# Six expert quarters and the second linear attention computed feature-major

## The chip, the cores and the metric

The kernel is one program on one core of a Trainium2 chip. Its metric is the device time of one execution in microseconds (us). The profile comes from one execution; it records every instruction of the engines TensorE (PE, with weight loads as PEld), VectorE (DVE), ScalarE (ACT), GpSimd (POOL) and SyncE (SP), and all transfers.

## The reference

Two layers of a graph transformer work on 128 nodes with 768 features in f32. Each layer adds a graph branch and a linear-attention branch to x, and then a feed-forward branch with experts. Two parts matter here. The first layer's feed-forward picks two of four experts for the whole input:

```python
_ACTS = [_gelu, jax.nn.silu, _mish, _gelu]
h = jnp.einsum('bld,edh->belh', x, w1) + b1[None, :, None, :]     # 768 -> 1536
h = jnp.stack([_ACTS[i](h[:, i]) for i in range(e)], axis=1)
out = jnp.einsum('belh,ehd->beld', h, w2) + b2[None, :, None, :]  # 1536 -> 768
y = jnp.einsum('be,beld->bld', gate, out) + x
```

The second layer's linear attention has 12 heads of 64 features:

```python
kv = jnp.einsum('bhnd,bhne->bhde', k, v) * SCALE
gq, gkv = _gelu(q), _gelu(kv)
out = jnp.einsum('bhtd,bhde->bhte', gq, gkv)
out = out.transpose(0, 2, 1, 3).reshape(b, n, c)
return out @ w_proj + b_proj
```

## The kernel before

Weights come in chunks of 768 rows by 384 columns (1152 KB) through `ring`, a buffer of eight slots. SyncE loads a slot again when the semaphore `units_done` says that its chunk was used. TensorE multiplies by `ring_unit` and `unit` (line 229): the activations, turned so that features lie on the partitions (`nodT`), are the stationary operand in six blocks of 128 columns, and the chunk is the moving operand, 384 columns wide. Each f32 product leaves two records in the profile, a transpose or a bf16 product one. The result in a bank of PSUM (B[0] to B[7]) is node-major: 128 nodes by 384 features.

**The experts.** The 1536 inner features of each of the two chosen experts are cut into quarters of 384. `QUARTERS` gives the order of (expert, quarter): (0,0), (1,0), (0,1), (0,2), (0,3), (1,1), (1,2), (1,3). For each:

- `up(i)` on TensorE: six products of 384 columns into B[i % 4], then the bias as one bf16 product of 96 rows by 384 columns (line 475), which signals `up_done`. From i = 4 on it waits until VectorE has read the bank (`act_ready`). The quarters 0 and 1 take their weights from a slot chosen at run time (line 463).
- `quarter(i)` on ScalarE: four operations (lines 762 to 766) that prepare the activation, then `soft_ready`.
- VectorE: six operations (lines 1091 to 1098). The last one writes `act_s`, a buffer of two quarters in `mix[:, 0, :]`, and signals `act_ready`.
- `turn(i)` on TensorE: three transposes (line 209) of the quarter into B[4 + i % 2], signal `act_tr`.
- `turned(i)` on ScalarE: a copy (line 771) into `heT[s]`, which lies in `zh` for the first expert and in `mix[:, 1:3]` for the second, signal `heT_saved`.
- `down(s, g)` on TensorE: two chunks by six blocks of `heT` into B[6] and B[7], where all parts of the output accumulate.

TensorE's order is written out by hand: up(0), up(1), the bias of the output (line 498), up(2), turn(0), up(3), turn(1), up(4), up(5), turn(2), up(6), turn(3), down(0,0), turn(4), up(7), turn(5), down(0,1), turn(6), turn(7), down(1,0), down(1,1). The next stage begins with a normalisation on VectorE (line 871).

**The linear attention of the second layer.** TensorE computes the six blocks of k and v (line 574). ScalarE applies gelu and writes the block-diagonal result to `zh[:, 0]` (line 815). TensorE multiplies (line 588) the turned queries `xnT` (stationary) by these blocks (moving) into B[6] and B[7], node-major. ScalarE copies both halves to `zh[:, 1]` (`lin1_saved`), TensorE turns them (line 209) into B[4] and B[5], and ScalarE copies these to `blk[:, 2048:]` (`lin1T_saved`). Then come the projection's two chunks, `l1(8)` and `l1(9)`, with that as stationary operand. Ahead of the second half of `l1(9)`, `alpha_turn(1)` (line 544) turns the weights of the graph attention. VectorE works on those meanwhile (lines 1132 to 1152) with an exponent on ScalarE (line 826), which stands behind the copies in ScalarE's order. After line 604 comes the last normalisation, and then the second layer's experts (lines 618 and 629).

Of the kernel before, what the change touches and what calls it, by code (L numbers as in the profile page):

```python
# [6 lines left out]
P = 128  # L7
D = 768
HALF = D // 2
KT = D // P  # L10
# [5 lines left out]
SLOTS = 8  # L16
# [25 lines left out]
QUARTERS = [(0, 0), (1, 0), (0, 1), (0, 2), (0, 3), (1, 1), (1, 2), (1, 3)]  # L42
# [14 lines left out]
def gps_kernel(nc, x, src, dst, edge, w_edge, be_row, chunks, moe_w, bias_rows, gate_b2, cols, vecs,  # L57
               cst, sel, out):
    f32, bf16, i32 = mybir.dt.float32, mybir.dt.bfloat16, mybir.dt.int32
    ALU, ACT, AX = mybir.AluOpType, mybir.ActivationFunctionType, mybir.AxisListType.X  # L60
    ctx = ExitStack()
    with ctx:
        sems = {}

        def S(name):
            if name not in sems:
                sems[name] = ctx.enter_context(nc.semaphore(name))
            return sems[name]
# [5 lines left out]
        ring = sb("ring", [P, SLOTS, CH])  # L74
# [5 lines left out]
        nodT = sb("nodT", [P, KT, P])  # L80
# [3 lines left out]
        zh = sb("zh", [P, 2, D])  # L84
        mix = sb("mix", [P, 3, D])
        blk = sb("blk", [P, 3072])
# [3 lines left out]
        btab = sb("btab", [96, 3 * D], bf16)  # L90
# [16 lines left out]
        par = sb("par", [P, 3, TOP_K])  # L107
        eidx = sb("eidx", [1, 8], mybir.dt.uint32)
        selx = sb("selx", [96, TOP_K * P], bf16)
# [8 lines left out]
        xnT = xnt[:, 0:D].rearrange("p (k n) -> p k n", k=KT)  # L118
# [14 lines left out]
        B = [ctx.enter_context(nc.psum_tensor(f"B{i}", [P, 512], f32)) for i in range(8)]  # L133
# [69 lines left out]
        def _(pe):  # L203
            mm = nc.tensor.matmul

            def transposes(src_tiles, bank, rows=P):

                for i, t in enumerate(src_tiles):
                    last = nc.tensor.transpose(bank[0:rows, i * P:(i + 1) * P], t, ident)  # L209
                return last  # L210

            def tiles(row, half, n=3, w=P):
                return [row[:, (half * n + i) * w:(half * n + i + 1) * w] for i in range(n)]
# [12 lines left out]
            def unit(bank, lhsT, chunk, start=False, stop=True, ks=WHOLE):  # L226

                for k in ks:
                    last = mm(bank[:, 0:HALF], lhsT[:, k, :], chunk[:, k * HALF:(k + 1) * HALF],  # L229
                              start=start and k == 0, stop=stop and k == KT - 1)  # L230
                return last
# [23 lines left out]
            for o, a, b in ((0, 2, 1), (P, 1, 0)):  # L255
                for t in range(ET):
                    last = mm(B[5][:, o:o + P], ohb[:, a, t, :], ohb[:, b, t, :], start=t == 0, stop=t == ET - 1)  # L257
# [7 lines left out]
            for k in range(2):  # L265
                for t in range(ET):
                    last = mm(B[4][:, k * P:(k + 1) * P], edg[:, t, k * P:(k + 1) * P], ohd32[:, t, :],  # L267
                              start=t == 0, stop=t == ET - 1)
# [7 lines left out]
            for f in range(KT):  # L276
                o = B[f // 3][:, f % 3 * P:(f % 3 + 1) * P]
# [9 lines left out]
            with pe.Fori(0, L_GNN) as l:  # L287
# [26 lines left out]
                c = C_LOOP + 4  # L314
# [134 lines left out]
            def up(i):  # L449

                s, q = QUARTERS[i]
                bank = B[i % 4]
                if i >= 4:
                    pe.wait_ge(S("act_ready"), i - 3)
                if q == 0:
                    for e in range(E_FFN if s == 0 else 0):
                        pe.wait_ge(S(f"slot{(R_FFN + e) % SLOTS}"), 16 * ((R_FFN + e) // SLOTS + 1))
                    for k in range(KT):
                        if i == 0 and k == 1:
                            pe.wait_ge(S("choice_ready"), 1)  # L460
                            mm(B[3][:, 0:4], con[0:1, K_ONE:K_ONE + P], choice0,
                               start=True, stop=True).then_inc(S("choice_done"), 1)
                        last = mm(  # L463
                           bank[:, 0:HALF], nodT[:, k, :],
                           ring[:, bass.ds(mine[s] + R_FFN % SLOTS, 1), k * HALF:(k + 1) * HALF]
                           .rearrange("p a n -> p (a n)"), start=k == 0, stop=False)
                    if s == 1:
                        last.then_inc(S("units_done"), E_FFN)
                else:
                    c = R_EXP + FFN_ORDER.index((s, q))  # L470
                    pe.wait_ge(S(f"slot{c % SLOTS}"), 16 * (c // SLOTS + 1))
                    unit(bank, nodT, ring[:, c % SLOTS, :], start=True, stop=False).then_inc(S("units_done"), 1)
                if i == 0:
                    pe.wait_ge(S("selx_ready"), 1)
                mm(bank[:, 0:HALF], selx[:, s * P:(s + 1) * P], btab[:, D + q * HALF:D + (q + 1) * HALF],
                   start=False, stop=True).then_inc(S("up_done"), 1)

            def turn(i):
                pe.wait_ge(S("act_ready"), i + 1)
                if i >= 2:  # L480
                    pe.wait_ge(S("heT_saved"), i - 1)
                transposes([act_s[:, i % 2, j * P:(j + 1) * P] for j in range(3)], B[4 + i % 2]).then_inc(S("act_tr"), 1)

            def down(s, g):
                for h in range(2):
                    c = R_EXP + FFN_ORDER.index((s, 4 + 2 * g + h))
                    pe.wait_ge(S("heT_saved"), QUARTERS.index((s, 2 * g + 1)) + 1)
                    ring_unit(c, c // SLOTS, B[6 + h], heT[s][:, 6 * g:6 * g + 6, :], stop=s == 1 and g == 1)

            pe.wait_ge(S("routed"), 1)  # L490
# [11 lines left out]
            turn(1)  # L502
            up(4)
            up(5)
            turn(2)
            up(6)
            turn(3)
            down(0, 0)
            turn(4)
            up(7)  # L510
            turn(5)
            down(0, 1)
            turn(6)
            turn(7)
            down(1, 0)
            down(1, 1)

# [66 lines left out]
            for h in range(2):  # L584
                pe.wait_ge(S("kv1_saved"), h + 1)
                for i in range(3):
                    g = 3 * h + i
                    last = mm(B[6 + h][:, i * P:(i + 1) * P], xnT[:, g, :], zh[:, 0, g * P:(g + 1) * P],
                              start=True, stop=True)
                last.then_inc(S("lin1_done"), 1)  # L590
            for h in range(2):
                pe.wait_ge(S("lin1_saved"), h + 1)
                transposes(tiles(zh[:, 1, :], h), B[4 + h]).then_inc(S("lin1_tr"), 1)
            l1T = blk[:, 2048:2048 + D].rearrange("p (k n) -> p k n", k=KT)
            pe.wait_ge(S("lin1T_saved"), 1)
            l1(8, B[0], l1T, stop=False, ks=FRONT)
# [60 lines left out]
        def _(act):  # L657
# [14 lines left out]
            def save(out_ap, in_ap, name):  # L672
                A(out_ap, in_ap, ACT.Copy).then_inc(S(name), 1)

            def h3(bank):
                return bank[:, 0:HALF]
# [91 lines left out]
            def turned(i):  # L768
                s, q = QUARTERS[i]
                act.wait_ge(S("act_tr"), i + 1)  # L770
                A(heT[s][:, q // 2, q % 2 * HALF:(q % 2 + 1) * HALF], h3(B[4 + i % 2]), ACT.Copy).then_inc(S("heT_saved"), 1)
# [2 lines left out]
            quarter(1)  # L774
            for i in range(2, 8):
                quarter(i)
                turned(i - 2)
            turned(6)
            turned(7)

            root(6)
            root(7)
# [32 lines left out]
                    last = A(dstk, srck, ACT.Gelu, scale=DM ** -0.5)  # L815
                last.then_inc(S("kv1_saved"), 1)
            act.wait_ge(S("lin1_done"), 1)
            save(zh[:, 1, 0:HALF], h3(B[6]), "lin1_saved")
            act.wait_ge(S("lin1_done"), 2)
            save(zh[:, 1, HALF:D], h3(B[7]), "lin1_saved")  # L820
            act.wait_ge(S("lin1_tr"), 1)
            save(blk[:, 2048:2048 + HALF], h3(B[4]), "lin1T_saved")
            act.wait_ge(S("lin1_tr"), 2)
            save(blk[:, 2048 + HALF:2048 + D], h3(B[5]), "lin1T_saved")
            act.wait_ge(S("gat_logit"), 2)
            A(blk[:, P:2 * P], blk[:, P:2 * P], ACT.Exp).then_inc(S("gat_exp"), 1)
            root(8)
# [16 lines left out]
        def _(dve):  # L844
# [16 lines left out]
            def h3(bank):  # L861
                return bank[:, 0:HALF]
# [220 lines left out]
            vv = agg[:, :, :].rearrange("p k n -> p (k n)")[:, 0:HALF]  # L1083
            den = agg[:, :, :].rearrange("p k n -> p (k n)")[:, HALF:D]
            rcp = ept[:, 0:HALF]
            act_s = mix[:, 0, :].rearrange("p (b n) -> p b n", b=2)
            for i, (s, q) in enumerate(QUARTERS):
                b = buf[:, i % 2]
                dve.wait_ge(S("soft_ready"), i + 1)

                link(V.tensor_tensor(vv, b[:, 2, :], b[:, 3, :], ALU.mult))
                link(V.tensor_scalar(den, vv, oh[:, s, 2:3], par[:, 0, s:s + 1], ALU.mult, ALU.add))
                link(V.reciprocal(rcp, den))  # L1093
                link(V.scalar_tensor_tensor(rcp, vv, par[:, 0, s:s + 1], rcp, ALU.subtract, ALU.mult))
                link(V.scalar_tensor_tensor(rcp, rcp, par[:, 1, s:s + 1], h3(B[i % 4]), ALU.mult, ALU.mult))
                if i >= 2:
                    dve.wait_ge(S("act_tr"), i - 1)
                V.scalar_tensor_tensor(act_s[:, i % 2, :], b[:, 1, :], par[:, 2, s:s + 1], rcp, ALU.mult,
                                       ALU.add).then_inc(S("act_ready"), 1)


# [203 lines left out]
```

## Time and profile before

| | us |
|---|---|
| median of 3 runs | 363.94 |
| lowest and highest run | 363.13, 365.5 |
| span of the profiled execution, first to last instruction | 361.4 |

The page of the profile gives each engine's busy time first, then the chain of work that ended last, and the costliest groups. In the table by stages the columns are: stretch, its length, the engines' busy times with their instructions, TensorE's granted clock, the share and the rate of the transfers. TensorE's records overlap, since their durations run to the modelled end; the pace is read from the chain, where each piece counts once.

### The profile page before, as it was taken

Reading aid. Unit: us, or ns where it says so; the run is one execution under the profiler, and the core shown is the slowest. Engines: PE = TensorE matmul, PEld = TensorE weight load, DVE = VectorE, ACT = ScalarE, POOL = GpSimd, SP = SyncE. Lnnn points to the kernel's source line nnn. Section 1 sums busy time; section 2 is a strip of 40 time slices with the busy share of each in tenths; the row PEclk is TensorE's granted clock in tenths of the full one; section 3 lists DMA queues with packets and bytes.
Section 4 is the critical chain, followed back from the end, with each engine's and each line's share of the span. In section 5 each row is a group of like instructions: output and inputs, shape, how many; then the busy total and the mean of one; then the engine's idle time right before and its main releaser. Section 6 shows DMA issues by size and latency. Waiting matters only on the chain.

```text
span 361.4 us, 3473 instructions
## 1 busy us (share of the span) xinstructions
PE 337.8 (93%) x1314; PEld 213.0 (59%) x1314; DVE 136.3 (38%) x255; ACT 71.9 (20%) x136; POOL 4.3 (1%) x9
## 2 busy tenths in 40 slices
PE   1999999999999999999996999999984999999796
PEld 1587656665665565567764555656643566575373
DVE  2840204102320325814404389999015131051323
ACT  2200002000100012213111435522201212124311
POOL 0000000000000001000000100000000000000000
PEclk9999999999999999999998799999996999999899
DMA  8999998868785877777994699997783061000001
GB/s 253 402 364 333 423 414 311 276 247 277 266 327 208 324 276 279 269 264 295 378 453 175 253 424 424 422 353 281 292 304 124 2 215 46 0 0 2 0 0 44
DMA packets 11702, 90.37 MB, mean 250 GB/s; under 512 B 1797, under 2 KB 2309, under 8 KB 2858
## 3 DMA queue, kind: packets, MB, share of 16 engines
q1 hardware_dynamic: 11690, 90.21, 66.6%
q8 instruction: 8, 0.13, 0.1%
q14 instruction: 4, 0.03, 0.0%
HBM read 89.81 MB, written 0.39 MB: 250 GB/s over the span
## 4 chain that ended last, share of the span: by engine, by line
PE 91%; DVE 4%; DMA 2%; issue 1%; ACT 1%; SPq 0%; ACTq 0%; DVEq 0%
PE B L229 68%; PE B L209 4%; PE B L618 3%; PE B L463 2%; DMA ring<-in_chunks 2%; PE B L267 2%; PE B L222 2%; PE B L295 1%; PE B L279 1%; PE B L629 1%; DVE st L871 1%; PE B L282 1%; PE B L217 1%; DVE nodes L883 1%; PE B L257 0%
## 5 line engine op out<-in xcount | busy, mean ns | idle before, releaser
L229 PE MATMUL B<-ring,nodT 128*128 128x384 f32 x288 | 96.5, 486 | 0.0
L229 PEld LDWEIGHTS B<-ring,nodT 128*128 128x128 f32 x288 | 53.7, 190 | 35.0 <-issue 2.3
L229 PE MATMUL B<-ring,zh 128*128 128x384 f32 x144 | 47.6, 486 | 0.0
L229 PEld LDWEIGHTS B<-ring,zh 128*128 128x128 f32 x144 | 26.9, 190 | 17.4
L229 PE MATMUL B<-ring,xnt 128*128 128x384 f32 x96 | 35.3, 518 | 1.4 <-DMA ring<-in_chunks 1.4
L871 DVE BATCH_NORM_STATS2 st<-B 128x6 f32<-128x384 f32 x12 | 6.8, 566 | 70.8 <-PE B L229 68.5
L229 PEld LDWEIGHTS B<-ring,xnt 128*128 128x128 f32 x96 | 19.2, 204 | 14.8 <-issue 4.2
L229 PE MATMUL B<-ring,agg 128*128 128x384 f32 x72 | 23.7, 486 | 0.0
L229 PE MATMUL B<-ring,mix 128*128 128x384 f32 x72 | 23.6, 486 | 0.0
L1093 DVE RECIPROCAL ept<-agg 128x384 f32<-128x384 f32 x8 | 20.4, 2553 | 0.3
L670 ACT ACTIVATE std<-mv,con 128x1 f32<-128x1 f32 x8 | 2.4, 295 | 90.1 <-DVE mv L878 72.5
L229 PEld LDWEIGHTS B<-ring,agg 128*128 128x128 f32 x72 | 13.7, 190 | 9.5
L229 PEld LDWEIGHTS B<-ring,mix 128*128 128x128 f32 x72 | 13.6, 190 | 9.3
L209 PE MATMUL B<-con,nodes 128*128 128x128 f32 x42 | 7.5, 322 | 9.9 <-DVE nodes L883 9.8
L229 PE MATMUL B<-ring,blk 128*128 128x384 f32 x48 | 16.0, 488 | 0.0
L209 PE MATMUL B<-con,mix 128*128 128x128 f32 x48 | 7.7, 291 | 6.5 <-DVE mix L883 6.5
L209 PEld LDWEIGHTS B<-con,nodes 128*128 128x128 f32 x42 | 5.6, 162 | 13.1 <-DVE nodes L883 11.9
L618 PE MATMUL B<-moe,nodT 128*128 128x256 f32 (+1 forms) x36 | 12.7, 507 | 0.1
L229 PEld LDWEIGHTS B<-ring,blk 128*128 128x128 f32 x48 | 9.0, 190 | 6.2 <-issue 0.2
L209 PEld LDWEIGHTS B<-con,mix 128*128 128x128 f32 x48 | 6.3, 151 | 9.0 <-issue 8.3
L229 PE MATMUL B<-early,nodT 128*128 128x384 f32 x24 | 10.0, 581 | 0.0
L962 DVE TENSOR_TENSOR nodes<-B,nodes 128x384 f32<-128x384 f32 x6 | 3.3, 558 | 17.5 <-PE B L229 17.5
(221 smaller groups left out, 330.5 us busy)
## 6 DMA issues: line engine op xcount, KB each, us to landing
ring<-in_chunks SPq DMA_DIRECT2D x64, 1152.0 KB, 5.2
moe<-in_moe_w SPq DMA_DIRECT2D x1, 4608.0 KB, 27.1
vec<-in_vecs SPq DMA_DIRECT2D x1, 2304.0 KB, 11.3
early<-in_chunks SPq DMA_DIRECT2D x2, 1152.0 KB, 15.8
moe<-in_edge SPq DMA_DIRECT2D x1, 2048.0 KB, 13.1
zh<-in_w_edge SPq DMA_DIRECT2D x1, 768.0 KB
early<-in_bias_rows SPq DMA_DIRECT2D x1, 576.0 KB, 26.1
X<-in_x SPq DMA_DIRECT2D x2, 192.0 KB, 2.4
```

The source lines that it names most:

```text
L209: last = nc.tensor.transpose(bank[0:rows, i * P:(i + 1) * P], t, ident)
L217: return mm(bank[:, 0:HALF], selb[:, row * P:(row + 1) * P], btab[:, half * HALF:(half + 1) * HALF], start=start, stop=stop)
L222: mm(bank[:, 0:HALF], ident, rows[:, h * HALF:(h + 1) * HALF], start=True, stop=False)
L229: last = mm(bank[:, 0:HALF], lhsT[:, k, :], chunk[:, k * HALF:(k + 1) * HALF], start=start and k == 0, stop=stop and k == KT - 1)
L267: last = mm(B[4][:, k * P:(k + 1) * P], edg[:, t, k * P:(k + 1) * P], ohd32[:, t, :], start=t == 0, stop=t == ET - 1)
L279: mm(o, we[:, k, f * P:(f + 1) * P], eat[:, k, :], start=k == 0, stop=False)
L282: last = mm(o, be_s[:, f * P:(f + 1) * P], deg[:, :], start=False, stop=True)
L295: last = mm(B[4 + h][:, i * P:(i + 1) * P], nodes[:, f * P:(f + 1) * P], apT[:, :], start=True, stop=True)
L463: last = mm(bank[:, 0:HALF], nodT[:, k, :], ring[:, bass.ds(mine[s] + R_FFN % SLOTS, 1), k * HALF:(k + 1) * HALF] .rearrange("p a n -> p ( ...
L618: last = mm(bank[:, cols], nodT[:, k, :], moe[:, o + cols.start:o + cols.stop], start=k == 0, stop=k == KT - 1)
L871: return mark(V.bn_stats(st[:, h, :], ap))
L1093: link(V.reciprocal(rcp, den))
```

## The change

Three edits. In the six quarters that are not a quarter 0, `up(i)` makes the chunk stationary in 18 blocks of 128 by 128 and `nodT` moving with 128 columns, so that the result in the bank is feature-major; the bias becomes three bf16 products with `btab` as stationary and `selx` as moving operand. VectorE's last operation then writes straight to `heT`, and the turns 2 to 7 and their copies are gone; `turn(0)` and `turn(1)` stay. `down(s, g)` waits for `act_ready`, and its first part for one copy as well. In the linear attention line 588 has its operands exchanged; the result is feature-major, and ScalarE copies it straight to `blk`; six transposes and two copies are gone.

```diff
@@ up(i) @@
                     c = R_EXP + FFN_ORDER.index((s, q))
                     pe.wait_ge(S(f"slot{c % SLOTS}"), 16 * (c // SLOTS + 1))
-                    unit(bank, nodT, ring[:, c % SLOTS, :], start=True, stop=False).then_inc(S("units_done"), 1)
+                    for j in range(3):
+                        cols_j = slice(j * P, (j + 1) * P)
+                        for k in range(KT):
+                            last = mm(bank[:, cols_j], ring[:, c % SLOTS, k * HALF + j * P:k * HALF + (j + 1) * P],
+                                      nodT[:, k, :], start=k == 0, stop=False)
+                        if j == 2:
+                            last.then_inc(S("units_done"), 1)
+                        o = D + q * HALF + j * P
+                        last = mm(bank[:, cols_j], btab[:, o:o + P], selx[:, s * P:(s + 1) * P], start=False, stop=True)
+                    last.then_inc(S("up_done"), 1)
+                    return
@@ turn(i), down(s, g) and the order @@
                 pe.wait_ge(S("act_ready"), i + 1)
-                if i >= 2:
-                    pe.wait_ge(S("heT_saved"), i - 1)
...
-                    pe.wait_ge(S("heT_saved"), QUARTERS.index((s, 2 * g + 1)) + 1)
+                    if g == 0:
+                        pe.wait_ge(S("heT_saved"), s + 1)
+                    pe.wait_ge(S("act_ready"), QUARTERS.index((s, 2 * g + 1)) + 1)
...
             up(5)
-            turn(2)
             up(6)
-            turn(3)
             down(0, 0)
-            turn(4)
             up(7)
-            turn(5)
             down(0, 1)
-            turn(6)
-            turn(7)
@@ the linear attention, TensorE and ScalarE @@
-                    last = mm(B[6 + h][:, i * P:(i + 1) * P], xnT[:, g, :], zh[:, 0, g * P:(g + 1) * P],
+                    last = mm(B[6 + h][:, i * P:(i + 1) * P], zh[:, 0, g * P:(g + 1) * P], xnT[:, g, :],
...
-            for h in range(2):
-                pe.wait_ge(S("lin1_saved"), h + 1)
-                transposes(tiles(zh[:, 1, :], h), B[4 + h]).then_inc(S("lin1_tr"), 1)
...
-            save(zh[:, 1, 0:HALF], h3(B[6]), "lin1_saved")
+            save(blk[:, 2048:2048 + HALF], h3(B[6]), "lin1T_saved")
             act.wait_ge(S("lin1_done"), 2)
-            save(zh[:, 1, HALF:D], h3(B[7]), "lin1_saved")
-            act.wait_ge(S("lin1_tr"), 1)
-            save(blk[:, 2048:2048 + HALF], h3(B[4]), "lin1T_saved")
-            act.wait_ge(S("lin1_tr"), 2)
-            save(blk[:, 2048 + HALF:2048 + D], h3(B[5]), "lin1T_saved")
+            save(blk[:, 2048 + HALF:2048 + D], h3(B[7]), "lin1T_saved")
@@ VectorE @@
-                if i >= 2:
-                    dve.wait_ge(S("act_tr"), i - 1)
-                V.scalar_tensor_tensor(act_s[:, i % 2, :], b[:, 1, :], par[:, 2, s:s + 1], rcp, ALU.mult,
+                he = act_s[:, i, :] if q == 0 else heT[s][:, q // 2, q % 2 * HALF:(q % 2 + 1) * HALF]
+                V.scalar_tensor_tensor(he, b[:, 1, :], par[:, 2, s:s + 1], rcp, ALU.mult,
                                        ALU.add).then_inc(S("act_ready"), 1)
```

## Rows read from the trace of the kernel before

**Rows 1.** Spans and granted clock of the core.

```profile
core 0: 361.4 us, clock 0.976
```

**Rows 2.** The page, busy time, share of the span and instructions of each engine.

```profile
PE 337.8 (93%) x1314; PEld 213.0 (59%) x1314; DVE 136.3 (38%) x255; ACT 71.9 (20%) x136; POOL 4.3 (1%) x9
```

**Rows 3.** Table by stages: experts, linear attention, second layer's experts.

```profile
212.00:254.53 42.53, 42.53 (x151) 25.86 (x152) 39.84 (x46) 16.21 (x32) 0.00 (x0) 1.00 0.94 377
...
319.60:326.00 6.40, 6.28 (x46) 5.08 (x45) 4.75 (x12) 3.25 (x9) 0.00 (x0) 1.00 0.00 0
...
338.60:347.00 8.40, 8.38 (x25) 4.42 (x26) 0.55 (x2) 2.52 (x4) 0.00 (x0) 0.80 0.00 0
```

**Rows 4.** Chain of waits in the experts: start us, us, what.

```profile
212.00 4.07 PE B L229 x12
216.06 0.16 PE B L475
216.23 0.33 PE B L209 x3
216.56 3.87 PE B L229 x12
```

**Rows 5.** Chain and costliest weight loads where products of 128 columns run.

```profile
20.06 1.79 PE B L257 x32
...
22.17 7.16 PE B L267 x64
...
30.92 0.64 PE B L279 x4
31.56 0.41 PE B L282 x2
...
L267 PEld LDWEIGHTS B<-moe 128*128 128x128 f32 x64 | 7.3, 192 | 0.1
```

**Rows 6.** Chain of waits from line 588 to the projection.

```profile
323.47 1.35 PE B L588 x12
324.85 0.50 ACT zh L673
325.35 0.04 issue
325.39 0.55 PE B L209 x3
```

**Rows 7.** Timeline about one bias product: start us, us, engine, line, operation.

```profile
228.03 0.81 PE L229 MATMUL B<-ring,nodT 128*128 128x384 f32 x2
...
228.35 0.10 PEld L475 LDWEIGHTS B<-btab,selx 96*128 96x128 bf16 x1
228.67 0.33 PE L475 MATMUL B<-btab,selx 96*128 96x384 bf16 x1
```

**Rows 8.** Timeline of VectorE and ScalarE in the experts.

```profile
218.34 0.47 ACT L771 ACTIVATE zh<-B 128x384 f32<-128x384 f32 x1
219.31 0.62 DVE L1098 SCALAR_TENSOR_TENSOR mix<-blk,par,ept 128x384 f32<-128x384 f32 x1
...
224.84 0.62 DVE L1098 SCALAR_TENSOR_TENSOR mix<-blk,par,ept 128x384 f32<-128x384 f32 x1
...
235.89 0.62 DVE L1098 SCALAR_TENSOR_TENSOR mix<-blk,par,ept 128x384 f32<-128x384 f32 x1
...
248.04 0.56 DVE L1091 TENSOR_TENSOR agg<-blk 128x384 f32<-128x384 f32 x1 [0.47 <-ACT blk L766]
...
253.03 0.62 DVE L1098 SCALAR_TENSOR_TENSOR mix<-blk,par,ept 128x384 f32<-128x384 f32 x1
```

**Rows 9.** Timeline of the linear attention's hand-over.

```profile
324.18 0.49 ACT L673 ACTIVATE zh<-B 128x384 f32<-128x384 f32 x1 [1.78 <-PE B L588]
...
324.72 0.31 PEld L209 LDWEIGHTS B<-con,zh 128*128 128x128 f32 x3
...
324.85 0.49 ACT L673 ACTIVATE zh<-B 128x384 f32<-128x384 f32 x1 [0.18 <-PE B L588]
...
325.31 0.49 ACT L673 ACTIVATE blk<-B 128x384 f32<-128x384 f32 x1
...
325.85 5.46 PEld L229 LDWEIGHTS B<-ring,blk 128*128 128x128 f32 x18
```

**Rows 10.** Timeline of the graph attention's weights, ready and turned.

```profile
328.97 0.29 DVE L1152 TENSOR_SCALAR blk<-blk,ab 128x128 f32<-128x128 f32 x1
...
331.76 0.27 PE L544 MATMUL B<-con,blk 128*128 128x128 f32 x1
```

**Rows 11.** Chain of waits, first product after the last normalisation.

```profile
338.62 7.09 PE B L618 x12
```

More of the change, by code:

```diff
@@ L776, in _ @@
                 quarter(i)
-                turned(i - 2)
-            turned(6)
-            turned(7)
+                if i < 4:
+                    turned(i - 2)
             root(6)
@@ L1085, in _ @@
             rcp = ept[:, 0:HALF]
+            heT = [zh[:, :, :], mix[:, 1:3, :]]
             act_s = mix[:, 0, :].rearrange("p (b n) -> p b n", b=2)
```

## The prediction

> **What bounds the kernel now.** I read the span and clock of the core first: 361.4 us at a mean granted clock of 0.976 [rows 1]. Then the page's busy shares: TensorE is busy 93% of the span, VectorE 38%, ScalarE 20% [rows 2]. What counts is whether this holds in the two stages that the change touches, so the table by stages comes next [rows 3]. From 212.00 to 254.53 us, the experts' six inner quarters with the first half of the down products, TensorE is busy 42.53 of 42.53 us at clock 1.00. VectorE is close behind with 39.84. From 319.6 to 326, the second layer's linear attention, TensorE is busy 6.28 of 6.40 by the record, but these ends are modelled. The chain of waits shows the real gap there: a step over ScalarE sits between two TensorE pieces [rows 6].
>
> So a change in the experts is worth what it takes from TensorE's instruction stream. No wait can be won there, for the chain in this stretch consists of TensorE pieces that touch one another [rows 4]. A change in the linear attention is worth what it takes from a short hand-over between TensorE and ScalarE.
>
> **Experts, what is removed and added per quarter.** An inner quarter now costs 3.87 us for six products (12 records, so 0.3225 each), 0.16 for the bias product with 384 columns, and 0.33 for its turn of three transposes [rows 4]. I take the bias as 0.165, the mean of the 0.16 and 0.17 that the chain shows. Together that is 4.365 us.
>
> Afterwards there are 18 products of 128 columns, 36 records, and each needs its own 128x128 f32 weights. The trace has the same shape at length: 64 records of line 267 in 7.16 us, 0.1119 each, with different weights for each product and one bank region accumulated again and again [rows 5]. The mean load is 192 ns by its record, but one fits into each 112 ns all the same, so loads are pipelined and hidden. 36 x 0.1119 = 4.03 us, which is 0.16 more than 3.87.
>
> The bias becomes three products of 128 bf16 columns. The nearest row for the stream itself is line 257, 32 records in 1.79 us, 0.056 each [rows 5]. But each of them has an f32 weight load behind it, which used to hide under 384 columns. Now only a 0.056 us stream covers it. Since the f32 pitch of line 267 is 0.112 for load and stream together, I bound the bias slot by 0.056 below (load hidden by what stands before it) and by 0.165 above (the wide bias as it is), and take one f32 pitch, 0.112. Three of them make 0.336, which is 0.17 more than the one before.
>
> Sum per quarter: 4.03 + 0.34 = 4.37 us against 4.365. The three transposes saved (0.33) are paid for by narrower products (0.16) and by bias slots (0.17). Six quarters: 0.0 us. With the bias slot at 0.056 the six would save 18 x 0.056 = 1.0 us; with 0.165 they would cost 18 x 0.053 = 1.0 us. Both go into the range.
>
> Rule against row, a first place. With weights of one row (line 282) between weights of 128 rows (line 279) the chain shows 0.64 + 0.41 = 1.05 us for six records [rows 5]. At the pitch of line 267 they would take 0.67, so a pair of changes costs 0.38. The bias weights here have 96 rows. Beside other weights of 128 rows they load while the last ring product is still streaming: load at 228.35, that stream ends only at 228.67, where the bias product starts [rows 7]. So I charge nothing for the change from 128 to 96 rows. The Trainium skill, page "TensorEngine Tiling (Array Packing)", section "Key Properties", says that changing the tiling mode drains TensorE. Its modes are of 128, 64 and 32 rows; the trace agrees for one row and shows no drain for 96. If 96 rows did count as a change, the drain would come at each of the 18 bias products, and that is rival B.
>
> **Experts, the other engines.** ScalarE loses six copies of about 0.48 us (line 771) [rows 8]. They are off the path: it mostly waited for TensorE or VectorE. VectorE keeps its six operations; only the place that the last one writes changes. Its pitch is 5.53 us per quarter, from one line 1098 to the next [rows 8]. TensorE gets through an up quarter in 4.37, so VectorE could become the bound only if a down product caught up with it. With 4.37 per quarter, up(2) from 212.00 and turns only after up(2) and up(3), down(0,0) starts near 234.6 and needs quarter 2 of VectorE's order (done about 225.5, one line 1098 after 224.84 plus its 0.62). down(0,1) starts near 246.7 and needs quarter 4, done about 236.5. up(7) starts near 242.3 and ends near 246.7, 0.9 later than now. VectorE waited for that quarter already and begins it at 248.04 [rows 8]; it would then end it near 254.6 in place of 253.65. down(1,1) needs it near 262.3. The least margin is 7.7 us. Where a copy stood between, down(0,0) now waits on VectorE itself, which can only be earlier. The weight loads of the ring wait for the count of used units. This count now comes within some 0.9 us of the old times, and TensorE never waited for a ring load in this stretch, so that costs nothing; without the margin the price would be those 0.9 us at most.
>
> **Linear attention of the second layer.** The six products of line 588 keep their size; operands swap places, so 1.35 us stays [rows 6]. Removed are two ScalarE copies to zh and six transposes with their waits. Now the chain goes: first half of line 588, copy to zh at 324.18 (0.49), transposes at 324.72, copy of the second half at 324.85, then at 325.31 the copy of the turned first half into blk, and loads for the projection at 325.85 [rows 9]. Afterwards the copy at 324.18 is already the one into blk, and its signal releases the projection where the transposes were released, at 324.72. Gain: 325.85 - 324.72 = 1.13 us; TensorE's second half of line 588 is then just issued, so no more is to be had. The second half's copy runs from 324.85 to 325.34, and the projection's back half needs it only 1.94 us after its start. It is on time.
>
> What is late next: after 18 records of projection (5.8 us) TensorE wants the second attention's weights, turned by line 544. VectorE had them ready at 328.97 + 0.29 = 329.26, and TensorE turned them at 331.76 [rows 10]. TensorE will want them at 330.6. ScalarE's exponent moves up too, because its table load follows the copies, so they will be ready near 328.1. Even unmoved they would be on time, by 1.4 us. From there on everything hangs on TensorE, and no transfer is outstanding: DMA moves nothing from 319.6 to 326 [rows 3]. So 1.13 us goes through to the end; bounds are 0.5 (one copy only) and 1.6 (with both small gaps of the transposes).
>
> **Sum.** 361.4 + 0.0 - 1.1 = 360.3 us of span. The median of the three runs is 363.94, which is 2.5 above this execution's span; that is what lies around it, or what this execution was better by. The predicted time is 363.94 - 1.1 = 362.8 us. A difference under 1% (3.6 us) I call no change, since the runs of before alone lie 2.4 us apart.
>
> **Rivals.**
> A. A drop of the clock vanishes or grows. After the last normalisation the first MoE product runs 12 records of 512 columns in 7.09 us [rows 11]. At the full-clock pitch of 384 columns, 0.3225 x 4/3 = 0.430, they would take 5.16, so 1.9 us are lost to the lower level of 1.2 GHz; the clock of that stage is 0.80 [rows 3]. TensorE stood idle ahead of it, from about 335.3 to 337.4. This stretch shifts by 1.1 us, and with it what the clock does. For: the same idle stretch could also leave the clock alone. Against: the change shortens no idle stretch longer than the 0.5 us ones around 325, and the spread of the runs is probably this already. 362.8 - 1.9 = 360.9, or 364.7 with as much again lost. Chance 0.10, half each way.
> B. The other side: the 96-row bias weights drain TensorE each time. Price as for one row: 18 pairs x 0.38 = 6.9 us, so 369.7. It decides from 0.27 us per pair on (4.8 over 18), where the time would be over 1% longer. Against it is the load at 228.35 under a running stream. Chance 0.05.
> C. Weight loads are not hidden once there are three times as many. 24 loads more per quarter at 0.11 each are 2.6 us, or 16 for six quarters: 378. Line 267 speaks against it [rows 5]. The Trainium skill, page "TensorE: Matmul & The Clock Gate", section "The mechanism", has the rule for this, that a load overlaps running products only when its row group differs; the trace disagrees, with 0.112 us per pair of load and product on the same rows. Chance 0.02.
> D. The linear attention gives nothing, because VectorE's attention chain or a clock change behind it eats it: 363.9. Its margin of 2.5 us speaks against it. Chance 0.06.
>
> **How the numbers follow.** The forecast has 0.77, with its own range from 361.7 to 363.9 (bias slot at 0.056 or 0.165, 1.0 us each way). The 0.10 of A and the 0.06 of D carry the range to 360.9 and 364.7, and I put it at 360.8 to 364.9; outside are B, C and some spread of the median. Below 360.3 lies only A together with cheap bias slots, 0.03. Above 367.6 lie B and C, 0.07. Within 1%: 0.90.
>
> **What would show it.** Right: line 229 has 72 records fewer with nodT, and in their place stand 216 records with ring as weights and nodT as moving operand, at a pitch near 0.112; a quarter in the chain takes 4.3 to 4.4 us; from the start of up(2) to the end of the last down product it is 58.0 us as before (212.00 to 270.05); the projection starts about 0.6 us after line 588's first copy begins, and from line 588 to the first statistics of the last normalisation it is 1.1 us shorter. Wrong: gaps between ring products and bias products (B), a pitch over 0.15 (C), VectorE named as releaser of a down product, or a wait ahead of line 544.

## The result and the profile after

| | before | after |
|---|---|---|
| median of 19 runs each, us | 363.13 | 360.27 |
| lowest and highest, us | 360.46, 365.5 | 358.43, 362.45 |
| span of the profiled execution, us | 361.4 | 356.8 |

The ratio is 0.9924, with a 95% interval from 0.9901 to 0.9948: 2.8 us faster (1.9 to 3.6), where 1.1 was forecast. By the bound of 1% it is still no change, but the time is clearly less than before, and the gain is more than twice the forecast. 360.27 lies below the low end of the range, 360.8.

The page of the changed kernel, busy times; they answer to [rows 2].

```profile
PE 332.9 (93%) x1446; PEld 220.8 (62%) x1446; DVE 136.2 (38%) x255; ACT 68.2 (19%) x128; POOL 4.3 (1%) x9
```

TensorE has 132 records more: 144 narrow and 12 bias records came, 18 + 6 transposes went. The chain of waits of the changed kernel shows a third of a quarter behind a turn, then one feature-major quarter and the first third of the next, the last stretch of the experts, and then the linear attention (start us, us, what). It answers to [rows 4] and [rows 6].

```profile
215.03 0.33 PE B L209 x3
215.36 1.34 PE B L475 x12
...
224.29 1.39 PE B L475 x12
225.69 0.06 PE B L480
225.75 1.39 PE B L475 x12
227.14 0.06 PE B L480
227.20 1.39 PE B L475 x12
228.59 0.06 PE B L480
228.65 1.39 PE B L475 x12
...
245.09 23.29 PE B L229 x72
268.41 0.57 DVE st L867
...
321.71 1.34 PE B L592 x12
323.06 5.98 PE B L229 x18
329.04 0.11 PE B L548
...
332.41 0.58 DVE st L867
...
335.73 5.39 PE B L619 x12
```

Two pieces of the chain before stand against it, the first statistics behind the experts and those of the last normalisation:

```profile
270.05 0.57 DVE st L871
...
335.30 0.57 DVE st L871
```

Three steps can be read off. A third of a quarter takes 1.39 + 0.06 = 1.45 us, so a quarter 4.35; at 0.1119 per record twelve are 1.34, and the bias slot is 1.45 - 1.34 = 0.11. The stretch from up(2) to the last down product takes 210.53 to 268.41, 57.88 us, against 58.05 before (212.00 to 270.05). And no copy stands between the six products, now line 592, and the projection: to the first statistics of the last normalisation it is 332.41 - 321.71 = 10.70 us. In the chain before, the same piece ran from 323.47 [rows 6] to 335.30, so 11.83.

VectorE was on time. This is its timeline: the last quarter, with its wait for ScalarE, and the attention's weights ahead of line 548.

```profile
247.33 0.56 DVE L1088 TENSOR_TENSOR agg<-blk 128x384 f32<-128x384 f32 x1 [1.23 <-ACT blk L767]
...
252.33 0.62 DVE L1094 SCALAR_TENSOR_TENSOR mix<-blk,par,ept 128x384 f32<-128x384 f32 x1
```

```profile
326.08 0.29 DVE L1148 TENSOR_SCALAR blk<-blk,ab 128x128 f32<-128x128 f32 x1
```

The last quarter is done at 252.95. down(1,1) starts behind 48 of the 72 records from 245.09 on, near 260.6. The attention's weights are ready at 326.37, and TensorE turns them only at 329.

The two profiled spans differ by 4.6 us, however. The changed stages make 0.17 + 1.13 = 1.3 of it. Another 1.70 is the first MoE product, 5.39 in place of 7.09 [rows 11], and 1.47 lies ahead of up(2), in code that the change does not touch. Of this, 0.69 is gained by the end of the first 24 ring products, and 0.78 between there and up(2), about the router. The last 0.1 lies behind the experts. The first product and the router are the clock, as the tables show; of the first 24 products only their durations speak, since the listed clock is 1.00 there in both (before, then after):

```profile
9.45 10.61 PE B L229 x24
```

```profile
9.92 9.45 PE B L229 x24
```

The next views are tables by stages of the kernel before, then after, over the router, the normalisation behind the experts, and the last normalisation; the third number from the right is the granted clock.

```profile
193.00:204.00 11.00, 8.12 (x32) 4.19 (x31) 5.18 (x23) 4.81 (x8) 1.80 (x1) 0.69 0.19 66
270.00:282.00 12.00, 6.45 (x17) 3.90 (x17) 5.86 (x14) 1.08 (x3) 0.74 (x1) 0.72 0.33 118
335.00:346.00 11.00, 8.74 (x24) 4.06 (x24) 2.98 (x7) 3.10 (x6) 0.00 (x0) 0.84 0.00 0
```

```profile
193.00:204.00 11.00, 8.26 (x34) 4.60 (x35) 6.22 (x30) 4.81 (x8) 1.80 (x1) 0.84 0.30 105
268.00:280.00 12.00, 6.46 (x17) 3.79 (x16) 5.86 (x14) 1.08 (x3) 0.74 (x1) 0.72 0.34 127
332.00:343.00 11.00, 8.74 (x36) 4.97 (x35) 3.62 (x11) 3.43 (x6) 0.00 (x0) 1.00 0.00 0
```

After each of three places where TensorE waits for a normalisation, the kernel before runs at the lower level, 1.2 GHz, for a while. The third place is an idle stretch of 2.14 us with six transposes behind it:

```profile
337.40 1.13 PE L209 MATMUL B<-con,nodes 128*128 128x128 f32 x6 [2.14 <-DVE nodes L883]
```

In the changed kernel this place is spared. One profile cannot say whether that is luck. It is not a typical pair either: the mean clock of a run adds up its falls (0.976 in the profile of before, 0.986 in that of after), and only 15 of 72 listed runs of the kernel before have 0.976 or 0.977. The question for the experiments was: 1.3 us are in the traces, so where do the other 1.5 come from?

### The profile page after: what moved, and what is told of

Read it like the earlier page. It is cut to its first block, busy times and chain, and to the rows that moved or that the text cites. A ratio compares the mean times of both kernels' runs of the same rounds, so it can differ in the third digit from the quotient of the medians.

```text
span 356.8 us, 3717 instructions
## 1 busy us (share of the span) xinstructions
PE 332.9 (93%) x1446; PEld 220.8 (62%) x1446; DVE 136.2 (38%) x255; ACT 68.2 (19%) x128; POOL 4.3 (1%) x9
## 4 chain that ended last, share of the span: by engine, by line
PE 91%; DVE 4%; DMA 2%; issue 1%; ACT 1%; SPq 0%; ACTq 0%; DVEq 0%
PE B L229 62%; PE B L475 7%; PE B L209 4%; PE B L619 3%; PE B L463 2%; DMA ring<-in_chunks 2%; PE B L267 2%; PE B L222 2%; PE B L295 1%; PE B L279 1%; PE B L630 1%; DVE st L867 1%; PE B L282 1%; PE B L217 1%; DVE nodes L879 1%
## 5 line engine op out<-in xcount | busy, mean ns | idle before, releaser
L229 PE MATMUL B<-ring,nodT 128*128 128x384 f32 x216 | 72.2, 486 | 0.0
L229 PEld LDWEIGHTS B<-ring,nodT 128*128 128x128 f32 x216 | 40.5, 190 | 26.3 <-issue 1.5
L229 PE MATMUL B<-ring,xnt 128*128 128x384 f32 x96 | 34.1, 504 | 1.4 <-DMA ring<-in_chunks 1.4
L475 PE MATMUL B<-nodT,ring 128*128 128x128 f32 x216 | 26.4, 279 | 0.0
L475 PEld LDWEIGHTS B<-nodT,ring 128*128 128x128 f32 x216 | 25.6, 192 | 1.0 <-issue 0.5
L209 PE MATMUL B<-con,mix 128*128 128x128 f32 x30 | 5.0, 303 | 7.0 <-DVE mix L879 7.0
L619 PE MATMUL B<-moe,nodT 128*128 128x256 f32 (+1 forms) x36 | 11.0, 455 | 0.1
```

What stands on the lines that cost most here:

```text
L475: last = mm(bank[:, cols_j], ring[:, c % SLOTS, k * HALF + j * P:k * HALF + (j + 1) * P], nodT[:, k, :], start=k == 0, stop=False)
L619: last = mm(bank[:, cols], nodT[:, k, :], moe[:, o + cols.start:o + cols.stop], start=k == 0, stop=k == KT - 1)
```

## The experiments

Each kernel ran interleaved with the kernel before on one chip; ratios are against those runs.

**One half of the change at a time.** The first kernel has the edit of the linear attention alone:

```diff
+                    last = mm(B[6 + h][:, i * P:(i + 1) * P], zh[:, 0, g * P:(g + 1) * P], xnT[:, g, :],
...
+            save(blk[:, 2048:2048 + HALF], h3(B[6]), "lin1T_saved")
```

> The kernel before with the edit of the linear attention alone (operands of line 588 exchanged, two copies and six transposes gone); the experts stay node-major. Theory 1 (the two traces show all that the change does directly: 1.1 us here and 0.2 us in the experts, and the rest of the 2.9 us is TensorE's clock, which fell less often in the runs of after): 1.1 us faster than before, give or take what the clock does, and the stretch from the six products to the last normalisation's first statistics is 10.7 us in place of 11.8. Theory 2 (the experts give more than their trace shows): 1.1 us here and no more, the surplus of about 1.5 us comes with the next kernel. Theory 3 (the surplus belongs to the linear attention, since its shorter hand-over lets the clock stay up in what follows): 2.5 us faster.

The second is the changed kernel with these lines as before:

```diff
-                    last = mm(B[6 + h][:, i * P:(i + 1) * P], zh[:, 0, g * P:(g + 1) * P], xnT[:, g, :],
+                    last = mm(B[6 + h][:, i * P:(i + 1) * P], xnT[:, g, :], zh[:, 0, g * P:(g + 1) * P],
```

> The changed kernel with the old linear attention, so that only the six quarters are feature-major. Theory 1: 0.2 us faster than before, which cannot be told from none. Theory 2: 1.7 us faster. Theory 3: 0.2 us faster. From up(2) to the end of the last down product 57.9 us in place of 58.05 under each of them, if the clock is at its upper level throughout.

The theories in these texts: 1, only the traced 1.3 us and falls of the clock that came less often in the runs of after; 2, the experts give more than their trace shows; 3, the surplus belongs to the linear attention.

The linear attention alone: 359.14 against 362.84, ratio 0.9917 (0.9877 to 0.9956). The experts alone: 363.27 against the same, 1.0 (0.9967 to 1.0033). So the experts give nothing that can be told from none, theory 2 is out, and the linear attention carries the effect of the change, surplus included. The clocks say the same: with the linear edit alone 6 of 8 runs have 0.986 and 2 have 0.99; with the experts alone it is 0.976 or 0.977 in 6 of 12, 0.981 in 5 and 0.99 in 1. No listed run of the kernel before has 0.986. The chains agree: with the linear edit alone from 322.19 to 332.89, which is 10.70 us; with the experts alone from 324.54 to 336.36, which is 11.82, and the copy stands in it again. Here are the chains of the first kernel and of the second.

```profile
322.19 1.34 PE B L588 x12
...
332.89 0.57 DVE st L864
...
336.21 5.39 PE B L615 x12
```

```profile
324.54 1.35 PE B L592 x12
325.91 0.50 ACT zh L677
...
336.36 0.57 DVE st L874
...
339.68 7.08 PE B L622 x12
```

**The clock held up.** Products of constants into an unused bank keep TensorE busy at the three places, in the kernel before and in the changed one:

```diff
+            def fill(n, bank):
+                for _i in range(n):
+                    mm(bank[:, 0:HALF], ident, con[:, 0:HALF], start=True, stop=True)
...
+            fill(3, B[3])      # ahead of the transposes before the router
+            fill(1, B[3])      # behind them
+            fill(8, B[0])      # after the last down product
+            fill(3, B[7])      # after line 604
```

> The kernel before with TensorE kept busy where it waits for the three normalisations outside the loop: 3 products of 128 by 384 f32 from the constants into an unused bank ahead of the transposes before the router and 1 behind them, 8 after the last down product, 3 after line 604. They change nothing in the result. In the traces of before and after the clock was at its lower level after each of these places (except the last one in after). Theory 1: the clock stays at its upper level, mean 0.995 or more in place of 0.976 to 0.99, and the kernel is 3 to 5 us faster than before, the last stage's first product takes 5.2 to 5.4 us in every profile. If the clock is not what tells these runs apart: at most 1 us faster or slower.

> The changed kernel with the same products added. With the clock held up in both, the difference between this kernel and the kernel before with the same products is what the change does by itself. Theory 1: 1.3 us (1.1 and 0.2). Theories 2 and 3 in the form that the surplus is work and waits and not the clock: 2.8 us. Its own time by theory 1 is near 358.

The kernel before became 358.52 (0.9882, 0.9838 to 0.9926), the changed one 357.35 (0.9862, 0.9818 to 0.9905), both against 362.84. Mean clocks were 0.998 to 1.0 in every run. With the clock up in both, the change is worth 1.2 us by the medians, where the traces have 1.3. The times alone do not exclude 2.8: there are six runs each, from 356.77 to 358.98 and from 356.28 to 358.1, and the intervals overlap. The two profiles, both with a mean clock of 1.000, are sharper. From up(2) to the end of the span it is 356.5 - 211.11 = 145.4 us in the kernel before with the products and 355.1 - 210.98 = 144.1 in the changed one, 1.3 apart and no more. These are their cores and the starts of up(2):

```profile
core 0: 356.5 us, clock 1.000
...
211.11 4.07 PE B L233 x12
```

```profile
core 0: 355.1 us, clock 1.000
...
210.98 1.53 PE B L481 x12
```

Two stages of the kernel before with the products, same places as above:

```profile
193.00:204.00 11.00, 9.68 (x44) 5.12 (x43) 5.89 (x27) 4.81 (x8) 1.80 (x1) 1.00 0.22 74
270.00:282.00 12.00, 11.43 (x39) 6.55 (x38) 5.09 (x12) 1.57 (x4) 0.74 (x1) 1.00 0.29 100
```

So the surplus is the clock, and it comes with the linear attention. That edit shortens no idle stretch at a normalisation, and it stands behind the first two of the three places: what it changes in the clock, it changes at the last. It can act in two ways: it closes a hole in TensorE's stream (theory 3b), or it lets what follows begin 1.1 us earlier (theory 3a).

**The time moved back, without the hole.** Ahead of the linear attention's products the changed kernel gets others:

```diff
             spread(1, B[2])
+            for _w in (384, 288):
+                mm(B[3][:, 0:_w], ident, con[:, 0:_w], start=True, stop=True)
```

> The changed kernel with two more products (384 and 288 f32 columns of constants into an unused bank, 1.13 us at the full clock) ahead of the linear attention's six products. TensorE's stream stays without a hole, and only the time of everything behind it moves back to where it was before the change. Theory 3a (whether the clock falls at the last normalisation depends on when TensorE falls idle there, counted from the earlier falls and rises): the fall at that place returns, mean clock 0.976 to 0.981 in most runs, and the median goes from 360.3 to about 362.9, 2.6 us for 1.13 us of work. Theory 3b (the clock stays up because the change closed the hole in TensorE's stream between the products and the projection): the clock stays as in the changed kernel, 0.981 to 0.991, and the median is 360.3 + 1.1 = 361.4.

361.63 us against 361.82 for the kernel before on this chip, ratio 0.9994 (0.9967 to 1.0022). Theory 3b wanted about 1.7 less than the kernel before, 0.9953, and that is outside. 1.13 us of work took back all of the 2.8 (the ratio moved by 0.0070, with both intervals about 2.5 us, 1.2 to 3.8, on two chips). The mean clocks of its 12 runs were 0.976 (3 runs), 0.981 (7) and 0.99 (2), those of the kernel before; 0.986, which 8 of the 19 runs of the changed kernel have, did not occur.

**The kernel before, later and earlier.** The same products, and then twice as much, in the kernel before:

```diff
+            for _w in (384, 384, 384, 192):
+                mm(B[3][:, 0:_w], ident, con[:, 0:_w], start=True, stop=True)
```

> The kernel before with the same two products at the same place; its transposes and copies stay. Both theories: 1.13 us of work more. Theory 3b: 363.0 + 1.1 = 364.1, clock as before. Theory 3a: the idle stretch at the last normalisation is moved once more by as much, so the fall may come less often; 362.5 to 364.1, with the clock telling which.

> The kernel before with 2.26 us of extra products at that place (three of 384 columns and one of 192). Theory 3a: moved this far the idle stretch falls where the clock mostly stays up, as it does 1.1 us earlier in the changed kernel; mean clock 0.986 or more in most runs and about 363.0 + 2.3 - 1.6 = 363.7, so nearly as fast as the kernel before in spite of the extra work. Theory 3b, or no dependence on the place in time: 365.3 and a clock of 0.976 to 0.981 as before.

With 1.13 us more: 362.9 against 361.82, 1.0031 (1.0002 to 1.006); clock 0.976 in 3 runs and 0.981 in 9. That is the work alone, which both theories allow. With 2.26 more: 363.83, 1.0054 (1.0025 to 1.0083), so 2.0 us slower (0.9 to 3.0). Theory 3a had said 0.7 and theory 3b 2.3; by time alone 3b is the nearer here. By the clock it is not: 4 of the 12 runs have 0.986 and none has 0.976. None of the 72 runs of the kernel before that were listed with their clocks has 0.986 (15 have 0.976 or 0.977, 45 have 0.981, 12 have 0.99 or 0.991). Theory 3a had expected 0.986 or more in most runs, and it came in 5 of 12, so the gain was there in a part of the runs only.

Then 1.29 us of TensorE's work was taken out further ahead, behind the second place, with the hole left as it was. The kernel leaves out one block of 128 features in the two units of the second layer's v, so its result is incomplete:

```diff
-            l1(4, B[0], nodT, start=True)
-            l1(5, B[1], nodT, start=True)
+            for j in (4, 5):
...
+                for k in range(KT - 1):
+                    last = mm(B[j - 4][:, 0:HALF], nodT[:, k, :], ring[:, c % SLOTS, k * HALF:(k + 1) * HALF],
+                              start=k == 0, stop=k == KT - 2)
```

> The kernel before with 1.29 us of TensorE's work taken out at another place, well ahead of the linear attention: the fifth and the sixth unit of the second layer's q, k, v leave out their last block of 128 features (so the values of v in that layer are incomplete). The linear attention keeps its copies, its transposes and the hole in TensorE's stream. Theory 3a: moved to an earlier time, the idle stretch at the last normalisation is mostly spared the fall, as in the changed kernel: 2.6 to 3.0 us faster for 1.29 us of work, clock 0.986 in a good share of the runs. Theory 3b: 1.3 us faster, and the clock is as in the kernel before (0.976 and 0.981).

360.14 against 361.64, 0.9934 (0.9901 to 0.9967): 2.4 us (1.2 to 3.6), for 1.29 us of work. The interval reaches down to theory 3b's 1.3. The clock decides: 6 of 10 runs are at 0.986, 4 at 0.981, none at 0.976. The kernel still has its copy and its hole. Its profiled run is one at 0.981, and its clock does not fall at the last place; so 0.981 in a list does not tell where the falls were.

The profiles of eight kernels can be put in one order. For each I read when the clock rose for good after the experts (a stretch of 2 us with mean clock c holds 4 x (1 - c) us of the lower level), and when the first statistics of the last normalisation began, where TensorE falls idle. The rows are those of the tables by stages: of before, after, after with 1.13 us more, before with 2.26 more, and before with 1.29 less, in that order.

```profile
280.00:282.00 2.00, 2.00 (x6) 1.01 (x6) 0.00 (x0) 0.00 (x0) 0.00 (x0) 0.75 0.00 0
339.00:343.00 4.00, 4.00 (x7) 1.57 (x6) 0.12 (x1) 1.52 (x2) 0.00 (x0) 0.57 0.00 0
```

```profile
278.00:280.00 2.00, 2.00 (x6) 1.14 (x5) 0.00 (x0) 0.00 (x0) 0.00 (x0) 0.72 0.00 0
335.00:339.00 4.00, 3.87 (x12) 1.94 (x12) 0.60 (x2) 2.54 (x4) 0.00 (x0) 1.00 0.00 0
```

```profile
280.00:282.00 2.00, 2.00 (x5) 1.05 (x4) 0.00 (x0) 0.00 (x0) 0.00 (x0) 0.68 0.00 0
339.00:343.00 4.00, 4.00 (x6) 1.52 (x5) 0.21 (x1) 1.60 (x2) 0.00 (x0) 0.57 0.00 0
```

```profile
280.00:282.00 2.00, 2.00 (x6) 1.10 (x5) 0.00 (x0) 0.00 (x0) 0.00 (x0) 0.77 0.00 0
340.00:344.00 4.00, 3.88 (x13) 1.78 (x12) 0.76 (x2) 2.54 (x4) 0.00 (x0) 1.00 0.00 0
```

```profile
281.00:283.00 2.00, 2.00 (x5) 1.03 (x5) 0.00 (x0) 0.00 (x0) 0.00 (x0) 0.71 0.00 0
338.00:342.00 4.00, 3.92 (x12) 1.79 (x11) 0.56 (x1) 2.27 (x4) 0.00 (x0) 1.00 0.00 0
```

| kernel | clock rose at | TensorE idle from | between | clock falls at the last normalisation |
|---|---|---|---|---|
| before, 1.29 less | 282.2 | 335.05 | 52.9 | no |
| after | 279.1 | 332.41 | 53.3 | no |
| before with the linear edit alone | 279.6 | 332.89 | 53.3 | no |
| after, 1.13 more | 281.3 | 335.38 | 54.1 | yes |
| after without the linear edit | 282.3 | 336.36 | 54.1 | yes |
| before | 281.0 | 335.30 | 54.3 | yes |
| before, 1.13 more | 281.2 | 336.55 | 55.3 | yes |
| before, 2.26 more | 280.9 | 337.57 | 56.6 | no |

In these profiles the same idle stretch is followed by a fall of the clock in the four kernels where it begins 54.1 to 55.3 us after the last rise, and by none in the other four, at 53.3 or less and at 56.6. Kernels with the hole stand on both sides, and so do kernels without it. This is one profile each and no rule: the column of the idle stretch's start sorts them as well (335.30 to 336.55 with a fall; up to 335.05 and 337.57 without), so what the time counts from is not shown. The runs of one kernel differ too, as their clocks say.

**The clock held up at the last place only.**

```diff
+            fill(3, B[7])      # after line 604, nothing at the two other places
```

> The kernel before with TensorE kept busy only where it waits for the last normalisation (3 products of 128 by 384 f32 behind line 604); the other two places stay idle. If the surplus of the change is the fall of the clock at this one place (theory 3a), holding the clock up here gives the kernel before about the same 1.6 us: faster by 1.2 to 1.9 us, mean clock one step higher (0.981 to 0.986). If the surplus lies elsewhere: 0 to 0.3 us.

> The changed kernel with the same three products at the same place. Theory 3a: the clock hardly fell here any more, so they give 0 to 0.4 us, and the difference to the kernel before with them is 1.3 us in place of 2.8. If the surplus lies elsewhere: the difference stays 2.8 us.

The kernel before with it: 361.45 against 361.64, 0.998 (0.9949 to 1.001). The changed kernel with it: 359.97, 0.9921 (0.9889 to 0.9954), as without it (0.9924). That the changed kernel gains nothing was expected. The kernel before should have gained 1.2 to 1.9 us; it gained 0.2, and the interval ends at 1.8. Between the two the medians leave 1.5 us, near the 1.3 expected and well under 2.8, but the intervals are too wide to weigh this much. No run of it had 0.976 and 4 of 12 had 0.985, where of the 24 runs of the kernel before beside it 4 had 0.976 and none 0.985 (0.981 in 6 against 17, 0.99 in 2 against 3). The expected direction is there in the clocks; the expected size in time was missed.

**All runs by their clocks.** Half of the time at the lower level is lost where TensorE sets the pace, so (1 - mean clock) x span is an upper estimate of what the clock took from a run. The table gives its mean over all runs of a kernel and over the runs of the kernel before beside it, their difference, and the difference of the mean times. The last column is the work by the traces (1.3 us for the change, 0.17 and 1.13 for its parts) plus the column "difference". For the changed kernel alone the runs beside it have no listed clocks, and the 72 others stand in.

| kernel | lost to the clock, us | kernel before, us | difference | mean time against before | work plus clock |
|---|---|---|---|---|---|
| after (19 runs) | 5.3 | 6.7 | -1.3 | -2.7 | -2.6 |
| linear edit alone (8) | 4.7 | 6.9 | -2.2 | -3.4 | -3.4 |
| experts alone (12) | 7.5 | 6.9 | +0.6 | +0.3 | +0.4 |
| after, 1.13 more (12) | 6.8 | 6.4 | +0.3 | -0.4 | +0.1 |
| before, 1.13 more (12) | 7.3 | 6.4 | +0.9 | +0.8 | +2.0 |
| before, 2.26 more (12) | 6.0 | 6.4 | -0.5 | +1.4 | +1.8 |
| before, 1.29 less (10) | 5.7 | 6.7 | -1.0 | -2.1 | -2.3 |
| before, last place kept busy (12) | 5.8 | 6.7 | -0.9 | -0.6 | -0.9 |
| after, last place kept busy (9) | 5.2 | 6.7 | -1.5 | -2.5 | -2.8 |

The differences have standard errors of 0.3 to 0.6 us. Within about that, the clocks account for the surplus of the changed kernel and for every other row but one, the kernel before with 1.13 more, which is 1.2 us faster than this estimate.

**Faster than both.** The changed kernel with the products at all three places, 357.35, is already the better version. The last run also keeps TensorE busy at the start:

```diff
+            pe.wait_ge(S("warm_ready"), 1)
+            for _i in range(13):
+                mm(B[0][:, :], warm[:, 0:P], warm[:, :], start=True, stop=True)
```

> The changed kernel with the products that keep the clock up at the three normalisations, and with bf16 products of 512 columns on zeros at the very start, 13 before the first transposes and 3 behind them, while TensorE waits for the first weights. In the traces so far the first 24 ring products run partly at the lower clock, 10.6 us in place of 7.7. If the clock is up when they start, 1 to 2.9 us faster than the same kernel without the start (357.35): 354.5 to 356.3. If zeros do not count as work for the clock, or the next stage waits for VectorE instead: no more than 1 us.

356.06 against 361.82, 0.9853 (0.9816 to 0.989). By the ratio that is 0.3 us better than without the start (0.9862), inside both intervals. At least 1 us was expected. The first 24 ring products did become faster, 8.20 us in place of 11.01, but the 64 f32 products behind the bias table began only 0.57 us earlier (21.75 against 22.32). The chain of waits tells why: TensorE no longer sets the end there, but the index transfer and VectorE's work on the one-hot matrices and the bias table do:

```profile
3.08 7.72 DMA sd_i<-in_dst
11.04 0.56 DVE xnt L909
11.77 4.51 DVE moe L913 x2
```

## Why the prediction was wrong

**Right, the experts.** The sum per quarter said 4.37 us against 4.365; the chain has 4.35, and the stretch became 0.17 shorter. The bias slot, taken as 0.112 between 0.056 and 0.165, is 0.11: its own stream takes 0.06, and the twelve records behind it take 1.39 where they take 1.34 behind a turn. The kernel with the experts alone is at 1.0. Rival B did not happen: a change between 96 and 128 rows costs at most these 0.05, against the 0.38 of its price. Whether they are a drain or the f32 load that the forecast put there, no run tells. Nor did C: three times as many loads run at the pitch of line 267. VectorE's margin ahead of down(1,1), forecast as 7.7 us, is 260.6 - 252.95 = 7.7.

**Right, the linear attention.** Forecast 1.13 us; in the chains 11.83 - 10.70 = 1.13. With the clock held up in both kernels the whole change is worth 1.2 by the medians and 1.3 by the profiles. The wait feared for line 548 did not come: its margin is 329.04 - 326.37 = 2.7 us, where 2.5 was worked out, so D fell too.

**Wrong, rival A's working.** It named the right place and price: the first MoE product takes 5.39 us when the clock stays up, 1.70 less than before, where 1.9 was estimated. What failed is the step after that: the argument that "the change shortens no idle stretch" of any length, and that the spread of the runs was "probably this already". So the clock stood in the sum at nothing, and the fall could come or go "half each way", with 0.05 for the side that happened. The runs show that it does not average out. Moving the last idle stretch by 1.1 us, with its length as it was, changed how often the clock falls there: the linear edit alone brought 0.986 or more in 8 of 8 runs, where the kernel before has it in 12 of 72, and in the changed kernel 1.13 us of useless work ahead of it brought 0.976 or 0.981 back in 10 of 12 runs. The term missing from the sum is 2.8 - 1.3 = 1.5 us (0.6 to 2.3 by the interval), about as much as the work saved. That the forecast is off by 2.5 us, 362.8 against 360.27, has a second part of 0.8: the base of 363.94, the median of three runs, became 363.13 over 19. The low end, 360.8, allowed for this one event as a whole (360.9), yet left no room for the scatter of the median around it.

Open: what in the chip makes the outcome depend on the time of the idle stretch, and from when it counts; why 1.13 us more in the kernel before cost 1.2 us less than its clocks suggest; and where the falls were in each run, since the listed mean does not say it. For the linear edit alone the surplus must come from the last place, for the first two lie ahead of the edit. The whole change also moves the second place, by 0.2 us, and what that does to the clock there was not told apart.

## What to carry to other kernels

Making the weights stationary to get a feature-major result and drop transposes is worth nothing on a busy TensorE when it narrows the moving operand from 384 to 128 columns: 24 more records and two more bias products eat three transposes. The same exchange is worth a full hand-over (1.1 us) where the stream waits for copy, transpose, copy. And where the clock falls behind an idle stretch in some runs and not in others, a small shift in time can be worth as much again as the work saved (here 1.5 and 1.3 us): compare two kernels with the clock held up by idle products, and then consider keeping them. Here they gave 4.3 us to the kernel before and, by the two ratios (0.9924 and 0.9862), 2.2 to the changed one.

## What was not expected of the hardware

- 1.13 us of extra products cost about 2.5 us in the changed kernel (from 0.9924 to 0.9994 of before) and 1.1 us in the kernel before (1.0031). The length of the next idle stretch was the same; only its place in time was not.
- An idle stretch filled with useless products made the kernel before 4.3 us faster (0.9882), although these products add nothing to the result.
- The mean granted clock can leave out a slow start: the changed kernel with the products shows 1.000, but its first 24 ring products take 11.01 us in place of the 7.74 that 24 take elsewhere. With other products ahead of them they take 8.20, so I read this as the lower level, though no row lists it there.

```profile
9.19 11.01 PE B L233 x24
```
